# Attention and channel-mix layer: exponentials of two key tiles by one activation of a whole bank, and a new order of all engines

## The diff under test

The tiles for the exponentials of the second keys (384 queries a head) and of the fourth keys (128 queries a head) become one tile `p_even` of 512 columns a head: columns 0 to 383 are the second keys, 384 to 511 the fourth. Where ScalarE read one bank by two activations, 384 and 128 columns, it reads it by one of 512. The number of units, the matmuls, the banks that they fill, the waits before the first unit of a key tile, and the masks stay in kind. `AT` is new for nearly every step (below only some rows), so the engines' lists, and with them the claims of banks and the issue of DMAs, come in another order. `HELPED` moves some steps between VectorE and GpSimd, or ScalarE for `center`.

```diff
 AT = {
-    "load_y": [53, 246, 1002, 1340],
+    "load_y": [161, 323, 835, 1152],
-    "normalize": [563, 708, 953, 1000, 1163, 1256, 1350],
+    "normalize": [652, 693, 960, 1000, 1141, 1260, 1353],
-    "load_o": [1369],
+    "load_o": [1115],
-    "mix_hi": [82, 173, 456, 900],
+    "mix_hi": [85, 168, 515, 1046],
-    "blank_q": [1, 164],
-    "blank_k": [0, 5],
-    "blank_v": [18],
-    "spreads": [405],
-    "load_w": [2, 3, 6, 8, 9, 57, 60],
-    "load_trig": [11],
+    "blank_q": [1, 147],
+    "blank_k": [0, 12],
+    "blank_v": [4],
+    "spreads": [1284],
+    "load_w": [2, 3, 6, 8, 47, 49, 56],
+    "load_trig": [9],
...
 HELPED = {
-    "mix_lo": (0, 1, 2),
+    "mix_lo": (0, 1),
     "blank_q": (),
     "blank_k": (0,),
-    "center": (0, 3, 14),
+    "center": (0, 3, 8, 12),
     "mul_QA": (0, 1),
-    "mul_QB": (0,),
-    "mul_KA": (0, 2, 3),
+    "mul_QB": (0, 3),
+    "mul_KA": (0,),
     "mul_KB": (0,),
-    "normalize": (3, 6),
+    "normalize": (),
     "rope_add_q": (0, 1),
     "rope_add_k": (0,),
-    "split_q_lo": (0, 1, 3),
-    "split_k_lo": (2,),
-    "ksq_lo": (0, 2, 3),
-    "y_gate": (),
-    "attn_lo": (2, 5),
+    "split_q_lo": (0, 1, 2),
+    "split_k_lo": (3,),
+    "ksq_lo": (0, 3),
+    "y_gate": (1,),
+    "attn_lo": (0, 1, 2, 3, 6),
 }
...
         p_first = sb("p_first", [P, GH, S])
-        p_second = sb("p_second", [P, GH, S - P])
+        p_even = sb("p_even", [P, GH, S])
         p_third = sb("p_third", [P, GH, S - 2 * P])
-        p_last = sb("p_last", [P, GH, S - 3 * P])
-        p_of = (p_first, p_second, p_third, p_last)
+        p_of = (p_first, p_even[:, :, 0:S - P], p_third, p_even[:, :, S - P:S])
...
-                for part, (kt, j, heads, _, _) in enumerate(EXP_UNITS[u]):
-                    earlier = group - 1
-                    if u == FIRST_UNIT[kt] and earlier >= 0:
-
-                        act.wait_ge(av_done, TT * earlier + KEY_ORDER.index(kt) + 1)
-                    view = exp_view(group, u, part)
-                    view = view[:, :, view.shape[2] - (S - P * kt):]
-                    h0 = 2 * (u % 2) + j
-                    last = nc.scalar.activation(p_of[kt][:, h0:h0 + heads, :], view, ACT.Exp, scale=DK ** -0.5)
-                last.then_inc(exp_done, 1)
+                parts = EXP_UNITS[u]
+                kt, j, heads, _, _ = parts[0]
+                if u == FIRST_UNIT[kt] and group:
+
+                    act.wait_ge(av_done, TT * (group - 1) + KEY_ORDER.index(kt) + 1)
+                h0 = 2 * (u % 2) + j
+                if len(parts) == 2:
+
+                    nc.scalar.activation(p_even[:, h0, :], bank_of("exp_pe", EXPS * group + u), ACT.Exp,
+                                         scale=DK ** -0.5).then_inc(exp_done, 1)
+                else:
+                    nc.scalar.activation(p_of[kt][:, h0:h0 + heads, :], exp_view(group, u, 0), ACT.Exp,
+                                         scale=DK ** -0.5).then_inc(exp_done, 1)
```

More of the change, by code:

```diff
@@ L44 @@
 AT = {
[L45 to L65, removed]
-    "load_y": [53, 246, 1002, 1340],
[L67 to L71, removed]
+    "aggr": [18, 71, 166, 324],
+    "rstd": [23, 74, 170, 467],
+    "T0": [34, 110, 241, 657],
+    "T1": [30, 115, 234, 659],
+    "rope_add_q": [86, 173, 392, 789],
+    "rope_add_k": [131, 230, 599, 931],
+    "split_q": [91, 178, 454, 819],
+    "split_q_lo": [106, 183, 493, 849],
+    "split_k": [137, 252, 611, 957],
+    "split_k_lo": [142, 286, 633, 972],
+    "read_V0": [184, 223, 593, 916],
+    "read_V1": [134, 187, 691, 874],
+    "read_K0": [100, 174, 497, 823],
+    "read_K1": [82, 200, 617, 1067],
+    "square": [102, 203, 758, 1187],
+    "ksq_hi": [109, 215, 804, 1282],
+    "ksq_lo": [114, 310, 809, 1314],
+    "read_R0": [132, 293, 689, 1360],
+    "read_R1": [124, 263, 713, 1191],
+    "read_F0": [158, 468, 978, 1372],
+    "read_F1": [148, 377, 998, 1362],
+    "load_y": [161, 323, 835, 1152],
+    "y_bias": [202, 432, 1024, 1356],
+    "y_gate": [245, 609, 1047, 1375],
+    "recip": [479, 618, 818, 892, 1064, 1194, 1310, 1359],
+    "spread": [541, 627, 852, 926, 1077, 1201, 1316],
+    "spread_read": [562, 663, 899, 955, 1108, 1235, 1343],
     "rows": [1364],
@@ L74 @@
     "normalize_last": [1378],
[L75 to L109, removed]
-    "num_last": [1367],
-    "normalize": [563, 708, 953, 1000, 1163, 1256, 1350],
@@ L112 @@
-    "attn_hi": [570, 714, 983, 1007, 1179, 1267, 1356],
-    "attn_lo": [648, 718, 1008, 1014, 1184, 1272, 1359],
-    "load_o": [1369],
[L115 to L123, removed]
-    "mix_hi": [82, 173, 456, 900],
@@ L125 @@
[L125 to L130, removed]
[8 rows of a table removed]
-    "turn": [192, 198, 201, 205, 208, 214, 218, 221, 226, 229, 232, 240, 244, 248, 257, 283, 287, 290, 299, 303,
[9 rows of a table removed]
@@ L149 @@
-    "high": [236, 311, 382, 445, 502, 566, 655, 732, 805, 883, 948, 1051, 1094, 1166, 1220, 1276],
-    "low": [237, 313, 386, 449, 505, 568, 674, 735, 813, 887, 954, 1055, 1098, 1169, 1227, 1279],
-    "exp_pe": [258, 259, 266, 267, 271, 272, 276, 292, 294, 330, 333, 334, 335, 345, 348, 350, 360, 361, 366, 380,
[8 rows of a table removed]
-    "exp": [262, 269, 274, 275, 281, 285, 289, 300, 302, 336, 338, 342, 344, 351, 355, 358, 365, 369, 375, 388,
[8 rows of a table removed]
-    "mask": [282, 305, 321, 349, 372, 395, 399, 402, 426, 447, 455, 464, 494, 519, 524, 532, 557, 609, 611, 613,
[7 rows of a table removed]
@@ L177 @@
-    "copy": [371, 430, 482, 561, 645, 755, 818, 868, 977, 1024, 1114, 1148, 1228, 1288, 1333, 1347],
-    "send_hi": [238, 312, 385, 458, 507, 569, 666, 734, 808, 888, 960, 1057, 1099, 1168, 1223, 1280],
-    "send_lo": [242, 317, 391, 454, 512, 574, 680, 740, 817, 894, 966, 1059, 1105, 1175, 1231, 1283],
-    "blank_q": [1, 164],
-    "blank_k": [0, 5],
-    "blank_v": [18],
-    "spreads": [405],
-    "load_w": [2, 3, 6, 8, 9, 57, 60],
-    "load_trig": [11],
-    "load_bo": [51],
-    "w_hi": [21, 23, 30, 38, 48, 61, 84, 120],
@@ L188 @@
-    "w_lo": [29, 37, 40, 45, 54, 90, 105, 127],
-    "shares": [35],
-    "wide": [59],
-    "bias": [95],
-    "bias_add": [124],
-    "read_QA": [67, 159, 328, 770],
-    "mul_QA": [77, 169, 354, 776],
-    "read_QB": [79, 155, 325, 720],
-    "mul_QB": [81, 161, 329, 742],
-    "read_KA": [94, 180, 407, 820],
-    "mul_KA": [108, 186, 488, 896],
-    "read_KB": [115, 211, 567, 905],
-    "mul_KB": [118, 220, 573, 911],
-    "warm": [4, 7, 10, 14, 16, 20, 22, 25, 28, 31, 33, 41, 44, 247, 252, 261, 1355, 1358, 1360, 1362, 1363, 1366,
-        1368, 1370, 1374, 1377, 1383, 1386, 1387, 1389, 1390, 1391, 1392, 1393, 1394, 1395, 1396, 1397],
+    "read_O0": [760, 1031, 1291, 1382],
@@ new lines @@
+    "read_O1": [743, 1027, 1296, 1386],
+    "QA": [59, 150, 318, 759],
+    "QA+": [63, 154, 322, 763],
+    "QB": [51, 136, 311, 711],
+    "QB+": [66, 139, 314, 714],
+    "KA": [55, 146, 391, 803],
+    "KA+": [61, 175, 394, 805],
+    "KB": [87, 199, 554, 898],
+    "KB+": [95, 206, 558, 901],
+    "V0": [163, 214, 581, 905],
+    "V0+": [172, 218, 585, 909],
+    "V1": [112, 167, 664, 863],
+    "V1+": [129, 177, 668, 868],
+    "K0": [80, 157, 485, 808],
+    "K0+": [90, 171, 490, 815],
@@ new lines @@
+    "K1": [70, 180, 602, 1055],
+    "K1+": [75, 196, 608, 1060],
+    "R0": [99, 281, 673, 1347],
+    "R0+": [107, 287, 677, 1354],
+    "R1": [103, 237, 704, 1182],
+    "R1+": [117, 248, 708, 1186],
+    "F0": [121, 455, 962, 1330],
+    "F0+": [125, 461, 966, 1351],
+    "F1": [133, 368, 970, 1332],
+    "F1+": [143, 373, 975, 1334],
+    "O0": [751, 1014, 1281, 1377],
+    "O0+": [755, 1025, 1285, 1380],
+    "O1": [731, 1017, 1275, 1374],
+    "O1+": [737, 1021, 1288, 1383],
+    "stats": [11, 13, 15, 17, 64, 65, 67, 69, 151, 160, 162, 164, 279, 290, 305, 308],
@@ new lines @@
+    "center": [25, 26, 29, 28, 76, 88, 96, 108, 176, 191, 219, 227, 487, 471, 495, 580],
+    "load_x": [0, 0, 38, 43, 119, 130, 247, 251],
+    "sum": [395, 437, 514, 587, 671, 802, 842, 871, 976, 1028, 1145, 1158, 1286, 1293, 1338, 1350],
+    "num": [460, 476, 521, 603, 761, 779, 820, 911, 1032, 1062, 1125, 1181, 1299, 1324, 1352],
+    "num_last": [1367],
+    "normalize": [652, 693, 960, 1000, 1141, 1260, 1353],
+    "attn_hi": [707, 715, 968, 1013, 1171, 1273, 1357],
+    "attn_lo": [716, 717, 1003, 1016, 1224, 1277, 1365],
@@ new lines @@
+    "load_o": [1115],
+    "store": [776, 798, 1059, 1120, 1369, 1373, 1385, 1389],
+    "hi_T0": [46, 116, 250, 666],
+    "low_T0": [50, 127, 258, 670],
+    "hi_T1": [58, 122, 242, 672],
+    "low_T1": [60, 135, 255, 679],
+    "rest_T0": [42, 118, 246, 662],
+    "rest_T1": [54, 128, 239, 676],
+    "mix_T0": [62, 140, 267, 674],
+    "mix_T1": [73, 153, 262, 681],
+    "mix_hi": [85, 168, 515, 1046],
+    "mix_lo": [92, 179, 559, 1061],
+    "load_q": [94, 98, 101, 104, 123, 126, 182, 186, 190, 265, 277, 283, 578, 582, 589, 598, 612, 634, 848, 862,
+        875, 880, 903, 907],
@@ new lines @@
```

(35 more changed lines are left out.)

## The computation

```python
xn = layernorm(x)
Q, K = rope(xn @ Wq.T + bq), rope(xn @ Wk.T + bk);  V = xn @ Wv.T + bv     # 16 heads of 16
w = softmax(where(causal, Q @ K.T / 4, -1e9))
attn = concat(w @ V) @ Wo.T + bo
prev = xn shifted by one token (zero first)
xr, xk = mu_r * xn + (1 - mu_r) * prev, mu_k * xn + (1 - mu_k) * prev
ffn = sigmoid(xr @ W_r) * (square(relu(xk @ W_k)) @ W_v)
out = x + attn + ffn
```

## Where the time went without the edit

| | |
|---|---|
| median of 3 executions | 239.28 us (238.47 to 240.14) |
| the profiled execution: its time, its span | 238.65 us, 236.6 us |
| spans of the 8 cores | 234.6 to 236.6 us |
| busy: TensorE, VectorE, ScalarE, GpSimd | 227.5, 192.3, 172.6, 135.8 us |
| the same as shares of the span | 96%, 81%, 73%, 57% |
| granted TensorE clock | 1.0 on seven cores, 0.993 on one |

### Its profile

One profiled execution on the slowest core, in us unless ns is written; L12 is line 12 of the kernel. 1 busy time (PEld: TensorE's weight loads), 2 busy tenths in 40 slices (PEclk: granted clock), 3 DMA queues, 4 the chain that ended last, 5 costly groups with the idle time before them and its releaser, 6 DMA issues.

```text
span 236.6 us, 5326 instructions; the slowest of 8 cores (234.6 to 236.6 us)
## 1 busy us (share of the span) xinstructions
PE 227.5 (96%) x1742; PEld 154.8 (65%) x1742; DVE 192.3 (81%) x670; ACT 172.6 (73%) x365; POOL 135.8 (57%) x142
## 2 busy tenths in 40 slices
PE   5899799999899999999999999999989999999999
PEld 2368698877566566567668765768656565556664
DVE  7798888999899899876997788999869999940411
ACT  7674996987959586888877786879745898897200
POOL 8502006599689835589815883199682574644370
DMA  6866299693940201244860025624952202002542
GB/s 123 275 117 166 71 225 206 130 232 63 248 119 17 70 7 31 75 113 121 198 185 1 17 82 150 173 76 128 215 155 69 62 23 76 4 24 42 163 125 89
DMA packets 20275, 26.42 MB, mean 112 GB/s; under 512 B 4248, under 2 KB 11160, under 8 KB 20248
## 3 DMA queue, kind: packets, MB, share of 16 engines
q1 hardware_dynamic: 19976, 25.95, 43.6%
q10 hardware_dynamic: 272, 0.14, 0.3%
HBM read 8.66 MB, written 2.33 MB: 46 GB/s over the span
## 4 chain that ended last, share of the span: by engine, by line
PE 58%; DVE 20%; DMA 10%; issue 4%; ACT 4%; POOL 2%; SPq 2%; DVEq 0%
DVE ring_ps L986 12%; PE av_ps L767 11%; PE ring_ps L654 10%; PE ring_ps L642 10%; PE ring_ps L750 9%; PE ring_ps L734 7%; PE ring_ps L677 5%; DMA p_second<-in_wc 4%; PE av_ps L778 4%; DMA p_first<-in_wv 3%; DMA x_in<-in_x 2%; DVE mx L986 2%; DVE mix L1054 1%; PE ring_ps L809 1%; SPq L518 1%
## 5 line engine op out<-in xcount | busy, mean ns | idle before, releaser
L986 DVE CUSTOM_DVE_ANT_0 ring_ps<-ring_ps,causal 128x128 f32<-128x128 f32 (+3 forms) x256 | 116.8, 518 | 9.9 <-PE ring_ps L734 9.3
L734 PE MATMUL ring_ps<-k_stack,q_stack 62*128 62x256 f32 (+2 forms) x256 | 50.5, 351 | 0.7 <-issue 0.7
L750 PE MATMUL ring_ps<-q_stack,k_stack 64*128 64x256 f32 (+2 forms) x256 | 50.3, 352 | 0.8 <-DVE mix L1054 0.8
L750 PEld LDWEIGHTS ring_ps<-q_stack,k_stack 64*128 64x128 f32 x256 | 32.5, 185 | 15.6 <-issue 8.2
L834 ACT ACTIVATE p_first<-ring_ps 128x512 f32<-128x512 f32 x64 | 34.6, 603 | 10.6 <-PE ring_ps L750 7.3
L734 PEld LDWEIGHTS ring_ps<-k_stack,q_stack 62*128 62x128 f32 x256 | 31.8, 185 | 10.5 <-issue 5.4
L986 DVE DVE_READ_ACCUMULATOR2_ANT mx<- 128x1 f32 x256 | 34.7, 136 | 0.0
L834 ACT ACTIVATE p_second<-ring_ps 128x384 f32<-128x384 f32 x64 | 32.5, 509 | 0.0
L1134 POOL TENSOR_SCALAR_AFFINE_SELECT p_second<-p_second 128x512 f32<-128x512 f32 x16 | 11.0, 688 | 26.3 <-ACT p_second L834 26.3
L778 PE MATMUL av_ps<-causal 128*128 128x512 bf16 x76 | 20.2, 419 | 2.5 <-POOL xa_lo L1105 2.5
L834 ACT ACTIVATE p_last<-ring_ps 128x128 f32<-128x128 f32 x64 | 18.4, 288 | 4.1 <-PE ring_ps L750 3.6
(11 more groups left out here) (159 smaller groups left out, 583.5 us busy)
## 6 DMA issues: line engine op xcount, KB each, us to landing
q_stack<-parts_q SPq DMA_DIRECT2D x24, 256.0 KB, 4.1
k_stack<-parts_k SPq DMA_DIRECT2D x24, 256.0 KB, 4.3
x_in<-in_x SPq DMA_DIRECT2D x8, 256.0 KB, 4.2
y<-in_x SPq DMA_DIRECT2D x4, 512.0 KB, 6.1
out_x<-y SPq DMA_DIRECT2D x8, 256.0 KB, 2.4
num<-av_sb SPq DMA_DIRECT2D x60, 32.0 KB, 2.0
rec<-rscratch SPq DMA_DIRECT2D x7, 256.0 KB, 3.5
trig_sb<-in_trig SPq DMA_DIRECT2D x1, 512.0 KB, 8.5
```

Source lines behind the costliest of these rows:

```text
L734: last = nc.tensor.matmul(bank[:, col:col + keys], q_stack[n % 2][rows, slot, P * qt:P * qt + P], k_stack[n % 2][rows, slot, 0:keys], star ...
L750: last = nc.tensor.matmul(exp_view(group, u, part)[:, h, :], k_stack[n % 2][rows, slot, P * kt:P * kt + P], q_stack[n % 2][rows, slot, q0: ...
L986: last = nc.vector.tensor_tensor_reduce(out=bank[:, col:col + keys], in0=bank[:, col:col + keys], in1=causal[:, S - keys:S], scale=1.0, sc ...
```

## A guess before measuring

The prediction took VectorE's maxima and TensorE to share the limit in the head groups, with weight DMAs on the path in the first 40 us. It summed 239.3 - 1.7 - 0.7 - 0.5 = 236.4 us, between 233.2 and 239.8 us.

## On the chip

The kernel now needs 0.67% less time.

The whole change takes 236.89 us (median of 20 runs, 235.61 to 240.58) against 238.47 us for the kernel before (20 runs on the same chip). In some executions of any kernel the cores of one die run at a lower granted clock; ratios, and all spans by core, leave those out, and medians of times do not. The ratio is 0.9933, 95% interval 0.9917 to 0.9950: 0.67% faster, 0.0067 x 238.5 = 1.6 us. The prediction had 236.4 us, 2.9 us faster, and gave 0.54 to a gain over 1%; the gain is under 1%.

A forecast was written before the change was run, and what follows sets the result against it.

The forecast's parts named there:

- The range: Whole kernel: predicted time between 233.2 and 239.8 us, around 236.4 us.
- the likeliest class: Whole kernel: faster by over 1%, chance 0.54; within 1% had 0.36, slower by over 1% had 0.10.
- VectorE and TensorE share the limit in the body and ScalarE has slack: Sixteen head groups, 40 to 215 us: VectorE's maxima take 9.5 of some 11 us; ScalarE is closest only from 190 us.
- a merged activation saves 194 ns and 12.4 us in all: ScalarE's exponentials: 64 pairs of 509 + 288 ns become 64 activations of 603 ns, 0.78 us saved a group.
- 1.7 us of it lies on the path: ScalarE's saving on the chain: about 0.5 us in body, 0.78 us before last masks, perhaps 0.5 us where 88% busy.
- 0.78 us of it in front of the last masks: End of the kernel: one group's ScalarE saving from the merge, 0.78 us, counts in full there.
- the moves of steps between VectorE and GpSimd are worth 0.7 us: Helpers: VectorE loses 6.9 us and takes 5.0, 1.9 us less; GpSimd gets about 4 us more; 0.7 us credited.
- the loads of y out of the weights' way are worth 0.5 us at the start: First 40 us, path through weight DMAs: the new order puts y's first 0.5 MB later; 0.5 us credited, an estimate.
- GpSimd's slower steps could hurt: Opposite case: GpSimd work ahead of masks TensorE awaits, 0.2 us lost in each of 16 groups, 242.5 us.
- the tables at 1.2 us: Order and helpers: 0.7 us credited for the helpers' moves and 0.5 us for y's later load at the start.

## Afterwards

### Why the direction was right and the size was not

The forecast was a gain of 2.9 us, to 236.4 us; measured were 1.6 us (ratio 0.9933) and 236.89 us. The range held; the likeliest class, over 1% faster, did not come. That the time itself lies within 0.5 us of the forecast is partly luck: the forecast counted from 239.3 us, the median of 3 runs, and 20 runs put the kernel before at 238.5 us.

The main cause of the gain is the new tables of order and of helpers (which engine takes a step); the merged activation gives the smaller part. With the tables alone and two activations to a bank the kernel took 237.46 us, ratio 0.9953 (1.1 us); with the merged activation alone 238.26 us, ratio 0.9965 (0.8 us). The intervals (0.9921 to 0.9985, 0.9942 to 0.9987) overlap, so by the slowest core's time the order of the two is not settled. By the median core's span it is: 235.5 us before, 235.1 us with the merge alone, 234.4 us with the tables alone, 233.2 us with both. So the tables are worth 1.1 us alone and 1.9 us on top of the merge, and the merge 0.4 us alone and 1.2 us on top of the tables. The new order does not give this by itself: with the helpers of before in it, and the merge, the median core was at 237.0 us, 1.3 us later than in the kernel before (235.7 us in the runs beside it). The old order with the new helpers was not run.

Point by point:

- That VectorE and TensorE share the limit in the body and ScalarE has slack: right in the main. In the two groups that were looked at where the old helpers put two multiplications, 1.2 us, back on VectorE, TensorE waited 0.8 and 0.7 us on its maxima.
- That a merged activation saves 194 ns and 12.4 us in all (509 + 288 - 603): this term was mis-sized threefold. The shown durations overlap: a pair of activations started every 0.54 us and a single one every 0.48 us, so a unit saves 0.06 us, and ScalarE's busy time fell from 172.6 to 168.6 us.
- That 1.7 us of it lies on the path, 0.78 us of it in front of the last masks: mis-sized as well, and by how much depends on the order. The merge moved the median core by 0.4 us in the old order and by 1.2 us in the new one. Of the 0.78 us at the end 0.3 came in the old order, where the time from the last negated maxima to the end went from 30.3 to 30.0 us with the merge alone, and nothing in the new one, where it is 30.3 us with and without the merge. In the profiled executions the body gives 0.9 us of the 1.2 (150.2 us in the median with the tables alone, 149.3 us with the merge on top): with two activations to a bank, three of eight cores lose 0.8 us in one group, where an addition on VectorE takes 2.7 us and not 1.5.
- That the moves of steps between VectorE and GpSimd are worth 0.7 us because VectorE gets 1.9 us less: its ground did not come about. VectorE's busy time did not fall but rose, from 192.3 to 193.0 us; one 128x512 subtraction at 220 us takes 1.9 to 2.2 us on every core, where the median of its kind is 0.69 us. Nor is a sum over the kernel the measure. With the helpers of before in the new order the kernel took 240.4 us (ratio 1.0052) and the median core was 3.8 us later than with the whole change. What counts is which group the step stands in: two multiplications put back on VectorE, 1.2 us, made one group 0.9 us longer. The 3.8 us are the table's worth in the new order, not against the kernel before, whose order suited its own table.
- That the loads of y out of the weights' way are worth 0.5 us at the start: right in kind, and between 0.4 and 0.9 us on the median core. The first negated maxima came at a median of 54.5 us before, 54.0 us with the merge alone (the loads as before) and 53.6 us in the whole change, one execution each. Moving the loads of y alone in the kernel before brought 53.5 us; putting the first of them back in the new kernel cost the median core 0.8 us over 11 runs.
- That GpSimd's slower steps could hurt: seen only at the end, and there on one core of eight. The new table gives the last normalization but one to GpSimd, where it takes 1.30 us against 0.69 us on VectorE, and the list of DMAs issues what it needs 1.4 us later after the last negated maxima. The Trainium skill ("GPSIMD Engine Reference", section "Engine selection") has GpSimd about 2 times slower for elementwise operations with two inputs; the trace agrees, with 1.31 against 0.68 us for the rotation's product and 1.9 times here. The tail, 30.2 to 30.3 us on all cores before, became 30.0 to 30.4 us on seven cores and 31.8 us on one, where the DMA that closes it took 4.40 us and not 2.93.
- What I did not see at all: the time is that of the slowest of eight cores. The median core gained 2.3 of the forecast 2.9 us, and the slowest core only 1.8 us. Some cores wait up to 2.8 us ahead of the first scores and end at 236 us where the others end at 233 us.

The total came out nearer than its terms: on the median core the merge was put at 1.7 us where it gave 0.4 to 1.2, and the tables at 1.2 us where they gave 1.1 to 1.9.

Left open: why a core straggles. On such cores the loads of k_stack land later (up to 10.3 us after their issue, 6.8 us on a core that does not straggle), and in 5 of the 6 runs with a core over 2 us behind, that core had a granted clock below 1; what makes the loads late, and whether the wait brings the lower clock, no run shows (one core waited 2.8 us and kept its clock). With the first load of y early, 5 of 11 runs still had such a core. Open too is which moves of the new order shorten the body by 1.7 us: on one core (3) the group behind the eighth negated maxima takes 1.8 us more than before, and those behind the ninth and the eleventh 1.7 us less each. So is what removed the wait of 0.6 to 0.9 us ahead of the last batch's first scores, which all cores had before. That the subtraction for the last keys went to VectorE is not the reason: with it on GpSimd the kernel took 236.9 us and did not wait there.

### What to carry to other kernels

Size a merge of instructions by the distance between their starts when they run back to back, never by the sum of their shown durations. Measure a part of a change both alone and on top of the rest: here the merge gave 0.4 us one way and 1.2 us the other. In a static schedule a helper's step is priced in the group where it stands: ask which engine TensorE waits for there, not what the engine has to do in all. When the metric is the slowest of many cores, read all spans: here the median core gained 2.3 us and the slowest 1.8 us.

### What was not expected of the hardware

- The same program let the first scores wait at most 0.5 us on six cores and 2.5 to 2.8 us on two, and the DMA that closes the tail took 2.93 us on one core and 4.40 us on another of the same execution.
- A load of 512 KB that waited in the list for a store held back the 256 KB loads behind it by 2.3 us, and a gather of 8 KB issued among them landed so late that VectorE stood 3.3 us at a reciprocal. Four numbers in a list made the kernel 1.2% slower.
- An operation can take much longer beside one on another engine. With two activations to a bank, VectorE's 128x1024 addition took 2.72 to 2.75 us on three cores and 1.46 to 1.55 us on five, and GpSimd's mask in the same place 0.66 us on the three and 1.64 us on the five.
